# Recurrent stage of a token-mixing kernel: exponential of the query into PSUM, residual joined on TensorE

## The diff under test

ScalarE writes the exponential to `query2` in PSUM, so VectorE's copy is gone, and VectorE's sum of the second query reads PSUM. On VectorE the first query's sum moves ahead of the wait for the exponential, the third update product behind it, and the second query's sum behind the keys' sums of the next step, with a wait for its end. The addition of the residual becomes a product of the unit matrix with the rows of `h`, accumulated with the output projection on TensorE, and ScalarE stores the sum to `h`.

```diff
+        def token_rows(t):
+
+            q = t // 2
+            if t % 2 == 0:
+                return (slice(0, P), 3 * q, 0), (slice(0, D), 3 * q + 1, D)
+            return (slice(D, P), 3 * q + 1, 0), (slice(0, P), 3 * q + 2, D)
...
+            def rows_out(t):
+
+                act.wait_ge(mixo_ready, t + 1)
+                for s, tile, c in token_rows(t):
+                    act.activation(h[s, tile, :], ps[s, OUT_BANK, 3 * P + c:3 * P + c + D], ACT.Copy).then_inc(mixo_used, 1)
...
                     act.wait_ge(soft_in, t)
-                    act.activation(QE2[:, :, :], QE2[:, :, :], ACT.Exp).then_inc(soft_exp, 1)
+                    act.activation(query2, QE2[:, :, :].rearrange("p (g u) d -> p g (u d)", g=3), ACT.Exp).then_inc(soft_exp, 1)
                     state_out(t - 1)
...
                     pre(t + 2)
+                if t:
+                    rows_out(t - 1)
             state_out(IMAGES - 1)
             transposed_state(IMAGES - 1)
+            rows_out(IMAGES - 1)
...
-                for o_, c0, c1 in parts:
+                for (o_, c0, c1), (s, tile, _) in zip(parts, token_rows(t)):
+                    mm(o_, ident[s, s], h[s, tile, :], stop=False)
                     for c in range(2):
-                        last = mm(o_, hsT[:, c, c0:c1], WoutT[:, c, :], start=(c == 0), stop=(c == 1))
+                        last = mm(o_, hsT[:, c, c0:c1], WoutT[:, c, :], start=False, stop=(c == 1))
                 last.then_inc(mixo_ready, 1)
...
-            st.then(dve.memset(QE2[:, :, :], 1.0))
...
-            def add_out(t):
-                dve.wait_ge(mixo_ready, t + 1)
...
-                for s, tile, c in parts:
-                    dve.tensor_tensor(h[s, tile, :], h[s, tile, :], ps[s, OUT_BANK, 3 * P + c:3 * P + c + D], ALU.add)\
-                       .then_inc(mixo_used, 1)
...
+                dve.wait_ge(query_ready, t + 1)
                 if t:
                     soft(t - 1)
+                else:
+                    st.count(dve.memset(query2, 1.0))
+                st.count(dve.tensor_reduce(qsum[:, 0:UNITS], QE1[t % 2][:, :, :], axis=AXL.X, op=ALU.add))
+                if t:
+                    dve.wait_ge(soft_exp, t)
                 update_chunk(t, 2)
-                dve.wait_ge(query_ready, t + 1)
-                for memory, query_ in enumerate((QE1[t % 2], QE2)):
-                    if t and memory == 1:
-                        dve.wait_ge(soft_exp, t)
-                    st.count(dve.tensor_reduce(qsum[:, UNITS * memory:UNITS * memory + UNITS], query_[:, :, :], axis=AXL.X, op=ALU.add))
-                if t:
-                    dve.wait_ge(hs_ready, t)
-                st.count(dve.tensor_copy(query2, QE2[:, :, :].rearrange("p (g u) d -> p g (u d)", g=3)))
                 sums = st.n
                 if more:
                     keys(t + 1)
+                if t:
+                    dve.wait_ge(hs_ready, t)
                 dve.wait_ge(vec, sums)
                 dve.sem_inc(queries_summed, 1)
+                st.then(dve.tensor_reduce(qsum[:, UNITS:BOTH].rearrange("p (g u) -> p g u", g=3),
+                                          query2.rearrange("p g (u d) -> p g u d", d=DH), axis=AXL.X, op=ALU.add))
                 st.count(dve.reciprocal(qsum[:, :], qsum[:, :]))
...
-                if t:
-                    add_out(t - 1)
-            add_out(IMAGES - 1)
             dve.wait_ge(mixo_used, 2 * IMAGES)
```

## The computation

```python
def rec_step(carry, inp):
    R, h = carry
    zt, kt, vt, bt = inp
    q_rec = jax.nn.softmax(h, axis=-1)
    v_old = jnp.einsum('bhij,bhj->bhi', R, kt)
    R = R + (bt * (vt - v_old))[..., :, None] * kt[..., None, :]
    h = zt + jnp.einsum('bhij,bhj->bhi', R, q_rec)
    return ((R, h), h)
...
out = hs.reshape(slen, bsz, H * DH)
out = jnp.einsum('sbe,de->sbd', out, out_W)
return x + out
```

## Baseline

| | |
|---|---|
| median of 3 runs | 1061.85 us (1061.52 to 1066.08) |
| profiled execution | 1060.27 us, span 1058.5 us |
| busy over the span | TensorE 846.7 us, VectorE 806.6 us, GpSimd 482.6 us, ScalarE 283.7 us |
| busy in 450 to 560 us | VectorE 97.54 of 110 us, GpSimd 100.19 |
| busy in 560 to 700 us | VectorE 137.18 of 140 us, GpSimd 122.52 |
| busy in 700 to 860 us | VectorE 157.43 of 160 us, GpSimd 134.20 |
| busy in 860 to 985 us | VectorE 108.77 of 125 us, GpSimd 68.73 |

### Its profile

How to read it: one execution, slowest core, us unless ns; L and a number is a source line. 1 busy time by engine, 2 the same in 40 slices (tenths; PEclk the granted TensorE clock), 3 DMA queues, 4 the chain that set the end, 5 groups by cost and what they waited for, 6 DMA issues and landing times. The chain is left out here.

```text
span 1058.5 us, 10621 instructions
## 1 busy us (share of the span) xinstructions
PE 846.7 (80%) x3626; PEld 531.4 (50%) x3626; DVE 806.6 (76%) x1059; ACT 283.7 (27%) x860; POOL 482.6 (46%) x200
## 2 busy tenths in 40 slices
PE   5988999965999067888888898987979797679473
PEld 5987777744444033444444554444535354345362
DVE  0235777756444828778999999999999999997687
ACT  0015766652444034332222112111110110000231
POOL 2000000010000027689999988977969696841101
PEclk9998999996999666788888988988889788999775
DMA  9600000000000000000000000000000000000001
GB/s 130 86 1 2 1 2 1 1 1 1 1 0 0 0 1 0 1 1 1 0 1 0 1 1 0 1 0 1 0 1 0 1 0 1 0 1 0 1 0 30
DMA packets 17618, 7.08 MB, mean 7 GB/s; under 512 B 10012, under 2 KB 17382, under 8 KB 17574
## 3 DMA queue, kind: packets, MB, share of 16 engines
q1 hardware_dynamic: 12960, 5.12, 3.6%
q10 hardware_dynamic: 4390, 1.24, 1.0%
q0 software_dynamic: 224, 0.14, 0.2%
HBM read 5.71 MB, written 0.79 MB: 6 GB/s over the span
## 5 line engine op out<-in xcount | busy, mean ns | idle before, releaser
L699 PE MATMUL ps<-prod,ident 128*128 128x384 f32 x816 | 312.0, 542 | 35.0 <-DVE prod L1321 35.0
L699 PEld LDWEIGHTS ps<-prod,ident 128*128 128x128 f32 x816 | 169.8, 213 | 185.9 <-issue 52.4
L417 POOL TENSOR_TENSOR prod<-keys 128x2304 f32<-128x2304 f32 (+2 forms) x45 | 203.4, 4534 | 57.2 <-DVE ps L1300 56.0
L1321 DVE TENSOR_TENSOR prod<-values,ps 128x1536 f32<-128x1536 f32 (+1 forms) x110 | 177.8, 1627 | 4.5 <-PE ps L699 3.9
L699 PE MATMUL ps<-slowT,xT 64*128 64x486 f32 (+3 forms) x224 | 95.9, 742 | 41.8 <-ACT beta L635 41.0
L425 POOL TENSOR_TENSOR prod<-keys,QE 128x1536 f32<-128x1536 f32 (+3 forms) x40 | 118.4, 2961 | 10.2 <-DVE ps L1334 10.1
L387 POOL MEMSET expert_mask<- 128x3072 f32 x1 | 2.7, 2657 | 226.3 <-DVE h L1184 226.3
L1300 DVE TENSOR_REDUCE ps<-prod 128x72 f32<-128x2304 f32 (+2 forms) x45 | 102.9, 2289 | 3.2 <-POOL prod L417 3.1
L408 POOL TENSOR_TENSOR keys<-exp_qk,relu_qk 128x384 f32<-128x384 f32 x16 | 15.9, 996 | 166.5 <-ACT beta L635 166.5
L549 ACT ACTIVATE probs<-ps,negmax 128x192 f32<-128x192 f32 x192 | 78.0, 419 | 45.0 <-DVE negmax L1155 44.4
L699 PE MATMUL ps<-xn,ident 128*128 128x384 f32 x208 | 73.2, 496 | 2.4 <-POOL xn L444 1.6
(11 more groups left out here) (202 smaller groups left out, 1330.4 us busy)
## 6 DMA issues: line engine op xcount, KB each, us to landing
pixels<-in_x_dram SPq DMA_DIRECT2D x48, 64.0 KB, 7.5
out_dram<-h SPq DMA_DIRECT2D x3, 256.0 KB, 2.6
W_raw<-in_L_ffn_W_dram SPq DMA_DIRECT2D x2, 256.0 KB, 3.9
h<-in_txt_dram ACTq DMA_DIRECT2D x2, 128.0 KB, 9.6
h<-in_txt_dram ACTq DMA_DIRECT2D x1, 256.0 KB, 19.2
W_sb<-in_L_ffn_W_dram SPq DMA_DIRECT2D x1, 256.0 KB, 4.4
tokW_raw<-in_L_tok_W_dram SPq DMA_DIRECT2D x1, 192.0 KB, 3.7
Wq_raw<-in_L_attn_Wq_dram ACTq DMA_DIRECT2D x1, 128.0 KB, 4.7
```

The lines of the kernel that those rows point to most:

```text
L417: pool.tensor_tensor(GRAM_ROWS[m % 2][:, 0:n, :], KK[:, 3 * c:3 * c + n, :], by_unit(KK[:, t, :], n), ALU.mult).then_inc(gram_prod, 1)
L699: return pe.matmul(o, lhsT, rhs, start=start, stop=stop)
L1321: dve.tensor_tensor(by_width(SUM_ROWS[m % 3][:, 0:n, :]), by_width(UU[:, first:first + n, :]), over_width(weights[:, first:first + n, :]), ...
```

## Expected

The prediction took VectorE to set the recurrent stage's pace. Its terms, 8.8 + 2 - 1.8 - 1.6 - 0.3, gave about 7 us saved, less 0.5 us swallowed: forecast 1055.4 us, range 1050.5 to 1060.5.

## On the chip

About level: a run takes 0.45% more time than it did.

The changed kernel takes 1066.13 us in the median against 1061.87 us before, a ratio of 1.0045 (95% interval 1.003 to 1.006): slower by about 0.45%, where about 0.6% faster was forecast. Its profiled execution has a span of 1064.3 us.

What follows compares the result with a forecast made beforehand.

Steps and rivals of the forecast that it cites:

- The step that failed: Recurrent stage, about 450 to 985 us: VectorE sets the pace; work moved to idle ScalarE and TensorE costs little.
- The wait in front of the maximum: VectorE waits for TensorE before the state's maximum, 16.3 us in nine of fifteen steps, swallowing savings just ahead of it.
- The copy's gain: Removing the second query's copy from VectorE saves 0.55 us in each of 16 steps, 8.8 us.
- The additions' 2 us: Two residual additions leave VectorE just ahead of the state's maximum: 4.8 us removed, 2 us of it counted.
- The exposed exponential: First query's sum, 0.5 us, covers a 0.52 us exponential starting 0.1 us later: 0.2 us wait in nine steps, 1.8 us.
- The strongest other side: Third update product 0.7 us later in nine steps delays TensorE's sums and last reading products: about 1065 us; slower, chance 0.06.

## Looking back

### Why the prediction was wrong

The change has two parts. In the query part ScalarE writes the exponential of the second query straight to PSUM, so that VectorE's copy is gone. In the residual part products of the unit matrix on TensorE, with two stores on ScalarE, replace VectorE's additions of the output rows. The kernel became 0.45% slower because these unit products were put on a chain through TensorE and ScalarE that sets the early steps of the recurrence. With the residual part alone the kernel took 1071.87 us, 0.73% more than before; with the query part alone 1062.35 us, not measurably different from before (ratio 0.9972 to 1.0002); with the whole change and the unit products made three times 1081.38 us, 1.69% more. When the output projection with its unit products was issued inside TensorE's wait for ScalarE, the residual part's price fell from 0.58% of the time to 0.12%, within the uncertainty.

- **The step that failed** was that VectorE sets the pace of the whole stage, and that what moves to ScalarE and TensorE, "both idle there", costs little. Counted from one maximum of the state on VectorE to the next, VectorE was nearly full only from step 6 on (392.4 of 402.1 us up to the fifteenth maximum); in steps 1 to 5 it was busy for 96.5 of 115.2 us, and TensorE for 98.2. In the early steps the chain was TensorE's queue with its waits for ScalarE: transposes, output projection, half of a later step's projection, the other half, sum of the reading, next sums. VectorE waited for the end of the reading, 12.9 us before and 14.5 us after in the maxima that end the first six steps. TensorE's idle time was waiting inside that chain: in step 2 1.02 us for ScalarE's transposed state just before the output projection, 2.20 us for ScalarE between the halves. The unit products were put behind the first wait and ahead of the projection, and ScalarE's wait for its first half grew from 2.95 to 3.43 us where the clock was high.
- **The wait in front of the maximum was read on one side only.** It was used to discount what VectorE would save there (rightly). That the same wait makes TensorE's work ahead of it worth its length was left out.
- **The copy's gain was mis-sized.** Taking the copy off VectorE was priced at 8.8 us, less 3.4 us of added waits. The whole query part gave about 1.4 us (ratio 0.9987), not told apart from nothing. In its profile VectorE worked 6.2 us less between the first and the fifteenth maximum (482.7 against 488.8 us), and that stretch was as long as before (517.35 against 517.33 us): the work became waiting. In steps 7 to 13 it did save 0.15 to 0.54 us a step. Step 14 lost 1.8 us again; the last sums there, the same 21 records, took 8.53 us at a mean granted clock of 0.80 in place of 6.82 us at 1.00.
- **The additions' 2 us**, what was to be left of 4.8 us, did not come: the residual part alone lost 0.73% of 1063.7 us, 7.8 us. (In step 2 the two additions kept VectorE 0.39 us, not the 0.3 us that was counted; this hardly matters.)
- **The exposed exponential was sized about right.** The prediction counted 0.2 us a step in which VectorE, with its third product moved behind the wait for ScalarE's exponential, would stand idle. In step 11 the third product starts 0.65 us after the first query's sum, which lasts 0.54 us, and a row follows its forerunner there after some 0.47 us otherwise: about 0.2 us.
- **A wait was missed but cost nothing.** The keys' sums, moved ahead of the second query's sum, waited 1.0 us in six steps for ScalarE's third instruction. With the keys' exponential put first that wait fell from 6.2 to 1.5 us and the time stayed (1067.27 us against 1066.13 us).
- **The strongest other side was the wrong one.** The forecast's slow case, a third update product 0.7 us late that would bring about 1065 us, came near the measured time by luck: with the query part alone that product is as late, and there is no loss.

Not settled is the share of TensorE's clock. ScalarE's six waits for the first half of the projection add up to 18.2 us before, 23.5 us in the profile of the change and 21.4 us with the residual part alone. The products at the high clock explain 6 times 0.48, 2.9 us; the rest of the change's 5.3 us is lower clock, for instance 3.06 us at a granted 0.60 for the first half of the projection in step 3, where before it took 1.93 us at 1.00 (2.4 GHz). The sums of the reading vary too: in step 2 they took 6.63 us at 0.63 against 5.35 us at 0.77. All four profiles with the unit products in the old place have 20.8 to 21.4 us in step 2, against 19.3 us in the two with the output projection there but no unit products; 0.48 us of that is one set of products at the high clock. Whether the later start of the projection brings the lower clock about was not tested, so how much of the loss is the products' own length and how much the clock stays open.

### What to carry to other kernels

Where a nearly full engine waits at the same instruction in step after step, it is not alone in setting those steps: follow that wait back, link by link, and price an addition to any link at its full length. An engine's idle time inside a chain is not room; room is the time in which it waits for an engine that does not need what is added, and the work placed in such a wait here, between two halves of a projection, cost 1.3 us in place of 6.2 us.

### What the hardware showed that was not expected

Code that the change does not touch varied by as much as the change cost. The kernel before and the one with the residual part alone do the same work up to the first maximum of the state, and it came at 411.92 and 416.03 us; over all eight kernels measured here, which differ little up to there, it came between 411.92 and 416.94 us. Part of it is TensorE's clock: shortly after the same idle 11.8 us (TensorE resumes at 245.41 us before and at 245.58 us after) the kernel before was granted the high level throughout these five microseconds,

```profile
250.00:255.00 5.00, 4.81 (x44) 4.72 (x43) 2.78 (x5) 1.24 (x2) 0.00 (x0) 1.00 0.00 0
```

and the kernel after was not:

```profile
250.00:255.00 5.00, 5.00 (x41) 5.00 (x39) 3.30 (x4) 2.14 (x3) 0.00 (x0) 0.84 0.00 0
```

(length, then busy us of TensorE, its weight loads, VectorE, ScalarE, GpSimd; the granted clock third from the end). The page "TensorE: Matmul & The Clock Gate" of the Trainium skill, section "What's actually happening", says that the same kernel runs a different number of matmuls at the low rate from run to run; these two rows, of work that both kernels share, agree. So two single profiles are compared from a common event on, here the first maximum, and not by their spans.
